# A mixture of experts, attention, and the same mixture again: routing of the first expert stage in five rounds, two of them among the tiles

## The chip, the cores and the metric

The kernel runs on one core of one Trainium2 chip. The metric is the device time of one execution in microseconds (us), the median of several runs. Engines in the profile: PE is TensorE's matrix multiplication (PEld its weight load), DVE is VectorE, ACT is ScalarE, POOL is GpSimd, SP is SyncE, which here only issues DMAs.

## What is computed

4096 tokens (16 sequences of 256) of 256 features pass through three residual steps, each on the layer norm of what came before:

```python
x = x + 0.5 * ffn(layernorm(x))
x = x + attention(layernorm(x))
x = x + 0.5 * ffn(layernorm(x))

# ffn: 8 experts, 2 for each token, hidden width 176
probs = softmax(h @ router_w.T); vals, idx = top_k(probs, 2); vals /= vals.sum()
y_e = (silu(h @ gate_e.T) * (h @ up_e.T)) @ down_e.T      # added with weight vals for the two chosen e
# attention: 16 heads of width 128, causal, all in float32
```

The same expert weights serve both expert stages.

## The kernel before, in words

**Data layout.** A token tile is 128 tokens; there are 32 of them, in 8 groups of four. The residual stays on the chip for the whole time. Float32 products are made of three products of split halves (`three`, L490 to L494): each operand is split into a high part, made by a ScalarE copy, and a low part, made by a VectorE subtraction (`split`, L970; `rows_hi` L809 and `rows_lo` L1196 for a tile's input, `hidden_hi` and `hidden_lo` for its hidden layer).

**First expert stage.** Before the first tile of expert work, all tokens are normalised and routed in four rounds of 8 token tiles (`RB`, `RT`, `RP`). For a round, VectorE makes the statistics (`ln_stats`, L982), POOL the reciprocal root (`ln_rstd`, L1462), VectorE the norm (`ln_norm`, L1000). PE transposes a pair of tiles (`ln_transpose`, L496), ScalarE copies it out (`xnt_copy`, L788), PE makes the router's logits (`router`, L509). Then VectorE finds the two best experts (`topk_a`, L1014), ScalarE takes one exponential (`gap`, L795), VectorE goes on (`topk_b`, L1040), PE counts ranks (`ranks`, L519), and `slots_out` (L1057) gives each token its row in each expert's region of the buffer `x_slots` in DRAM. POOL scatters the normalised rows there, two indirect DMAs for each token tile, 64 in all (`scatter`, L1474). From the fill counts VectorE builds the list of expert tiles in two phases (`list_need`, `list_prefix`, `list_out`, from L1084), each of which SP copies into a table (`tile_list`, L380). The first phase, 24 tiles (`FIRST`, L56), uses the counts after two rounds; the second, the rest of 72 tiles, those after all rounds. The order before the first tile is written out by hand, from L1422 on for VectorE.

**The tile loop.** `ffn_tiles` of each engine (SP L424, PE L597, ScalarE L854, VectorE L1229) runs 72 tiles of 128 rows. SP reads a tile's rows (`load_rows`, L403) into a ring of 4 buffers; PE turns tile i+1 (`turn`, L531, transposes at L538), multiplies gate and up of tile i, turns the hidden layer of tile i-1, and multiplies down for tile i-2. SP reads the first tiles when the first two rounds are scattered, and waits at i = 24 for the second table, for zero rows at each expert's end (`zero_end`, L395) and for all rounds:

```python
if i == FIRST[f]:
    sp.wait_ge(s_list, 32 * (2 * f + 2))
    sp.wait_ge(s_zero, 16 * E * (f + 1) + 32)
    sp.wait_ge(*scattered(RB if f == 0 else RB + G))
```

In the first stage ScalarE stores the results to `y_rows` every second tile (`store`, L839). While tiles run, POOL first finishes the scatters, then splits the attention weights, then gathers the first group's results.

**Attention.** 8 groups of 512 tokens, 16 heads each, 128 heads in one sequence on PE (`head`, L686). In head h PE projects q, k and v of h while it works on the probabilities of h-1 and the output product of h-2 (`project_out`, L675, which needs the split of z by VectorE at L1358). At head 0 the projection of q comes behind the output product, and needs the split of the next group's input (`x_split`, L1299), made by VectorE in head 15. POOL normalises the probabilities (`normalise`, L1531). Beside this, each group finds the rows of the next group's expert results (`rows_find` and `rows_out`, L1174 and L1182, in heads 2 and 3), POOL gathers them from head 3 on (`gather_one`, L1498), and VectorE adds them; and the group before is normalised and routed for the last stage (`attention_group`, L1360).

**Last expert stage.** The same tile loop. Rows come from `x_carry`, with a target index in each; POOL scatters each tile's result to `y_tokens` (`tokens_out`, L1523). SP issues, all in one queue and in this order of iterations, the reads of the tiles, the reads of a group's results (`load_tokens`, L411, two DMAs of 512 KB, at `TOKENS_AT`) and the stores of the output (`store_out`, L419, at `OUT_AT`). A tile's read waits until its ring buffer has been turned and its targets taken by VectorE (`target_of`, L1192). From i = 49 on VectorE adds one token tile of results per iteration (`add_tile`, L1274).

## Time and profile before

| what | us |
|---|---|
| median of 3 runs (1673.98 to 1675.26) | 1674.44 |
| the profiled execution, its own time | 1672.47 |
| its span, first to last instruction | 1670.3 |

| engine | busy us | share of the span | instructions |
|---|---|---|---|
| PE | 1556.0 | 93% | 10304 |
| DVE | 1032.3 | 62% | 3547 |
| ACT | 776.9 | 47% | 2213 |
| POOL | 573.1 | 34% | 852 |

A row of the timeline gives the start, the time and the engine with line and operation; in square brackets stands how long the engine stood idle before it, and what ended that. A row of busy times gives a stretch and its length, the busy time and number of instructions of PE, PEld, DVE, ACT and POOL, PEclk, the busy share of the DMA engines, and GB/s. A row of waits gives who waited for what, us in total, how many times, and the longest. Rows of the chain of waits (start, us, what) are pieces of the one chain that ended last. "SPq" and "ACTq" are the queues in which these engines issue DMAs. PEclk is the clock that PE was granted, 1.00 for 2.4 GHz. A share of busy time says little across stages; the stages are read one by one.

### The profile page before, as it was taken

How to read it: one execution, taken by the hardware profiler on the slowest of the kernel's cores; microseconds unless marked ns; L12 is line 12 of the kernel's file. 1: busy time of each engine (PE TensorE's matmuls, PEld its weight loads, DVE VectorE, ACT ScalarE, POOL GpSimd, SP SyncE). 2: the span in 40 equal slices, each digit the busy share in tenths (PEclk: the TensorE clock that was granted, in tenths of full speed). 3: DMA queues.
4: the chain of work that ended last, by engine and by line, in shares of the span. 5: the costliest groups of instructions: out<-in, count | busy, mean ns of one | idle time of the engine just before them, and what ended most of it. 6: DMA issues, size and time to landing. Idle time of an engine off the chain costs nothing.

```text
span 1670.3 us, 32641 instructions
## 1 busy us (share of the span) xinstructions
PE 1556.0 (93%) x10304; PEld 1423.5 (85%) x10304; DVE 1032.3 (62%) x3547; ACT 776.9 (47%) x2213; POOL 573.1 (34%) x852
## 2 busy tenths in 40 slices
PE   5499999999999999999999999999999999889995
PEld 5489988988898888889888988988898898778984
DVE  6766765665655556555656655565655556667676
ACT  1345554554444444444444444444444455445542
POOL 2766102322333232432333242323334222325432
PEclk9999999999999999999999999999999999989998
DMA  6394532000000000000000000000000011225556
GB/s 246 105 305 138 149 112 97 20 1 1 14 14 20 8 23 4 27 14 14 14 14 20 7 24 10 20 8 20 14 14 20 22 46 31 68 70 156 168 183 226
DMA packets 70879, 102.95 MB, mean 62 GB/s; under 512 B 9149, under 2 KB 58173, under 8 KB 70717
## 3 DMA queue, kind: packets, MB, share of 16 engines
q1 hardware_dynamic: 48252, 56.75, 11.3%
q0 software_dynamic: 12672, 34.69, 6.1%
q10 hardware_dynamic: 9792, 9.44, 1.6%
q8 instruction: 91, 1.49, 0.4%
q14 instruction: 72, 0.58, 0.1%
HBM read 58.56 MB, written 42.28 MB: 60 GB/s over the span
## 4 chain that ended last, share of the span: by engine, by line
PE 74%; DVE 12%; issue 5%; ACT 3%; POOL 2%; DMA 2%; SPq 1%; DVEq 0%; POOLq 0%; ACTq 0%
PE bank L492 16%; PE bank L493 15%; PE bank L494 15%; PE bank L653 6%; PE bank L671 5%; PE bank L660 5%; PE bank L652 3%; PE bank L672 3%; DMA lo_plain<-x_carry 2%; POOL area L1536 2%; PE bank L538 2%; ACT area L884 1%; PE bank L515 1%; PE bank L505 1%; PE bank L568 1%
## 5 line engine op out<-in xcount | busy, mean ns | idle before, releaser
L1536 POOL TENSOR_TENSOR area<-area,rsum 128x128 f32<-128x128 f32 (+1 forms) x512 | 248.7, 506 | 768.4 <-DVE rsum L1325 768.2
L770 ACT ACTIVATE area<-bank 128x512 f32<-128x512 f32 (+1 forms) x528 | 282.9, 538 | 421.2 <-PE bank L494 241.6
L492 PE MATMUL bank<-wall_hi,xhi 128*128 128x256 f32 (+2 forms) x1088 | 357.5, 329 | 4.9 <-DVE xlo L1198 4.3
L884 ACT ACTIVATE area<-area,nmax 128x128 f32<-128x128 f32 (+1 forms) x512 | 228.2, 447 | 276.0 <-DVE nmax L1319 275.9
L1331 DVE COPY area<-bank 128x384 f32<-128x384 f32 x256 | 142.5, 557 | 313.7 <-PE bank L660 311.7
L493 PE MATMUL bank<-wall_lo,xhi 128*128 128x256 f32 (+2 forms) x1088 | 322.6, 297 | 0.0
L494 PE MATMUL bank<-wall_hi,xlo 128*128 128x256 f32 (+2 forms) x1088 | 319.5, 294 | 0.0
L1319 DVE CUSTOM_DVE_ANT_0 area<-bank,causal 128x128 f32<-128x128 f32 (+1 forms) x512 | 162.6, 355 | 109.6 <-PE bank L653 106.6
L492 PEld LDWEIGHTS bank<-wall_hi,xhi 128*128 128x128 f32 (+1 forms) x1088 | 207.3, 191 | 11.7 <-issue 9.8
L492 PE MATMUL bank<-xhi,wall_hi 128*128 128x512 f32 x512 | 213.1, 416 | 2.5 <-DVE xlo L1302 2.5
L493 PEld LDWEIGHTS bank<-wall_lo,xhi 128*128 128x128 f32 (+1 forms) x1088 | 209.7, 193 | 0.1
L494 PEld LDWEIGHTS bank<-wall_hi,xlo 128*128 128x128 f32 (+1 forms) x1088 | 208.2, 191 | 0.0
L494 PE MATMUL bank<-xhi,wall_lo 128*128 128x512 f32 x512 | 202.9, 396 | 0.0
L492 PE MATMUL bank<-wall_hi 128*128 128x256 f32 x512 | 191.1, 373 | 12.6 <-DVE wall_lo L1358 11.7
L493 PE MATMUL bank<-xlo,wall_hi 128*128 128x512 f32 x512 | 201.4, 393 | 0.0
L1336 DVE TENSOR_TENSOR resid<-bank,resid 128x512 f32<-128x512 f32 x256 | 175.6, 686 | 6.6 <-PE bank L494 6.5
L671 PE MATMUL bank<-area 128*128 128x256 f32 x512 | 153.9, 382 | 6.3 <-DVE area L1331 6.1
L653 PE MATMUL bank<-area 128*128 128x256 f32 x512 | 153.4, 381 | 0.0
L493 PE MATMUL bank<-wall_lo,wall_hi 128*128 128x256 f32 x512 | 143.6, 280 | 0.0
L494 PE MATMUL bank<-wall_hi,wall_lo 128*128 128x256 f32 x512 | 143.6, 280 | 0.0
L660 PE MATMUL bank<-ident,area 128*128 128x128 f32 x768 | 127.4, 275 | 12.7 <-POOL area L1536 12.7
L770 ACT ACTIVATE xhi<-bank 128x256 fp32r<-128x256 f32 (+1 forms) x288 | 109.5, 381 | 39.4 <-PE bank L538 36.3
(162 smaller groups left out, 2841.2 us busy)
## 6 DMA issues: line engine op xcount, KB each, us to landing
lo_plain<-ffn_w_dram SPq DMA_DIRECT2D x16, 608.0 KB, 7.5
lo_plain<-x_carry SPq DMA_DIRECT2D x72, 129.0 KB
area<-x_slots SPq DMA_DIRECT2D x72, 128.0 KB
y_rows<-area ACTq DMA_DIRECT2D x36, 256.0 KB, 2.9
resid<-x_dram SPq DMA_DIRECT2D x8, 512.0 KB, 7.1
lo_plain<-qk_w_dram SPq DMA_DIRECT2D x8, 512.0 KB, 5.7
hi_plain<-y_tokens SPq DMA_DIRECT2D x8, 512.0 KB, 5.4
lo_plain<-y_tokens SPq DMA_DIRECT2D x8, 512.0 KB, 5.0
```

The costliest lines, as they stand in the source:

```text
L492: mm(out_, a_hi, b_hi, start=start, stop=False, **kw)
L493: mm(out_, a_hi, b_lo, start=False, stop=False, **kw)
L494: return mm(out_, a_lo, b_hi, start=False, stop=stop, **kw)
L653: mm(s_ps[:, P:3 * P], q_sb[:, o + P:o + S], k_sb[:, o:o + S], start=True, stop=True).then_inc(s_done, 1)
L660: last = nc.tensor.transpose(pt_ps[:, i * P:(i + 1) * P], prob[b][:, i * P:(i + 1) * P], ident[:])
L671: mm(z_ps[:, b * S:(b + 1) * S], v[:, cs:cs + DH], pt_sb[:, 0:S], start=True, stop=False)
L770: copy = lambda o, i: nc.scalar.activation(o, i, ACT.Copy)
L884: nc.scalar.activation(prob[b][:, cs], prob[b][:, cs], ACT.Exp, bias=nmax[:, b, i:i + 1], scale=-1.0, accum_out=psum_e[:, b, i:i + 1]).the ...
L1319: v.tensor_tensor_reduce(out=prob[b][:, cs], in0=s_ps[:, cs], in1=causal[:, ms], scale=-1.0 / DH ** 0.5, scalar=3e38, op0=ALU.add, op1=ALU ...
L1331: v.tensor_copy(pt_sb, pt_ps[:, 0:3 * P]).then_inc(pt_out, 1)
L1336: v.tensor_tensor(r, wo_ps[:], r, ALU.add).then_inc(wo_added, 1)
L1536: p.tensor_tensor(prob[b][:, cs], prob[b][:, cs], rsum[:, b, i:i + 1].to_broadcast([P, w]), ALU.mult).then_inc(norm_done, 1)
```

## The change

Tokens are routed in rounds of 4, 4, 8, 8 and 8 tiles. The first three come before the first expert tile; the logits of the last two are kept in SBUF, and their choice, ranks and slots stand in iterations 0 to 6 and 8 to 14 of the first stage's tile loop. The first phase of the tile list uses the counts after rounds 1 and 2 (8 and 16 token tiles) and lists whole tiles only, in the order in which they fill; SP waits for the first two rounds before tile 0, for the third before tile 8, for all before tile 24. The second phase is built in iterations 16 to 18, and the zero rows move from iterations 4 to 11 to iterations 18 to 21, two in each. The norms of these rounds move from VectorE to ScalarE, as an Identity with scale and bias, for which POOL makes two more small products. In the last stage the ring of reads has 8 buffers, and the reads of results and the stores of the output go to ScalarE's queue, at other iterations. In attention VectorE's split of the next group's input moves to the end of head 15, and the row search to the two heads on either side of a group's start. `early_choice` is `topk_a`, `topk_i` (cut out of `topk_a`) and `topk_b`; `early_slots` is `slots_out`; `keep_logits` copies a round's logits.

```diff
-RB = 4
-RT = ALLT // RB
-RP = RT // 2
+SIZES = (4, 4, 8, 8, 8)
+RB = len(SIZES)
+RT = max(SIZES)
+FROM = tuple(sum(SIZES[:r]) for r in range(RB + 1))
+PAIRS = ALLT // 2
+PART_FROM = (0, 2, 3, RB + B * S // 512 - 1)
...
+RANKS_AT, GAPS_AT = (4, 8, 11), (3, 7, 11)
-TOKENS_AT = (47, 48, 56, 60, 64, 68)
-OUT_AT = (57, 61, 65, 69)
+TOKENS_AT = (45, 46, 54, 58, 62, 66, 70)
+OUT_AT = (54, 58, 62, 66, 70)
+RING = 8
-NEED_LEVELS = (((range(1, 3),), (range(1, 5, 3),)),
+NEED_LEVELS = (((range(2, 4),), (range(1, 6, 4),)),
...
@@ SP, load_rows and ffn_tiles
-                n = f * MT + i
-                if not early(n, UNROLL):
-                    sp.wait_ge(xt_done, n - UNROLL + 1)
-                if f == 1 and i >= UNROLL:
-                    sp.wait_ge(target_done, i - UNROLL + 1)
-                sp.dma_start(xin[f][i % UNROLL], (x_slots, x_carry)[f][bass.ds(row, P), :]).then_inc(s_xin[i % UNROLL], 16)
+                if f == 0:
+                    if i >= UNROLL:
+                        sp.wait_ge(xt_done, i - UNROLL + 1)
+                    sp.dma_start(xin[0][i % UNROLL], x_slots[bass.ds(row, P), :]).then_inc(s_xin[i % UNROLL], 16)
+                else:
+                    if i >= RING:
+                        sp.wait_ge(xt_done, MT + i - RING + 1)
+                        sp.wait_ge(target_done, i - RING + 1)
+                    sp.dma_start(xin[1][i % RING], x_carry[bass.ds(row, P), :]).then_inc(s_carry[i % RING], 16)
...
+                    if f == 0 and i == 8:
+                        sp.wait_ge(*scattered(3))
...
-                    zero_at = (4, 18)[f]
-                    if i == zero_at:
+                    if i == 18:
                         sp.wait_ge(end_done, f + 1)
-                    if zero_at <= i < zero_at + E:
-                        zero_end(f, i - zero_at)
-                    if i == (16, 24)[f]:
+                    if f == 0 and 18 <= i < 18 + E // 2:
+                        zero_end(0, 2 * (i - 18))
+                        zero_end(0, 2 * (i - 18) + 1)
+                    if f == 1 and 18 <= i < 18 + E:
+                        zero_end(1, i - 18)
+                    if i == (22, 24)[f]:
                         tile_list(f, 1)
...
-                    if f == 1 and i in TOKENS_AT:
-                        load_tokens(TOKENS_AT.index(i))
-                    if f == 1 and i in OUT_AT:
-                        store_out(OUT_AT.index(i))
...
-            sp.wait_ge(wo_done, 2 * ((G - 1) * NH + 10))
+            sp.wait_ge(wo_done, 2 * ((G - 1) * NH + 12))
@@ PE
+            def late_route(i):
+                if i in (5, 13):
+                    ranks(3 + i // 8, RT, ln_ps)
@@ ScalarE (load_tokens and store_out are SP's, with act. for sp.)
+            def norm_pair(q):
+                r = max(r for r in range(RB) if FROM[r] <= 2 * q)
+                act.wait_ge(rstd_done, r + 1)
+                act.wait_ge(s_x[q // 2], 16)
+                for t in (2 * q, 2 * q + 1):
+                    last = nc.scalar.activation(xn_all[t], rows(t // TILES, t % TILES * D, D), ACT.Identity, bias=shift_all[:, t:t + 1],
+                                                scale=rstd_all[:, t:t + 1])
+                last.then_inc(xn_done, 1)
...
+                    if f == 0 and i in (2, 10):
+                        gap(3 + i // 8, RT)
...
+                        if i in TOKENS_AT:
+                            load_tokens(TOKENS_AT.index(i))
+                        if i in OUT_AT:
+                            store_out(OUT_AT.index(i))
...
-            for q in range(RB * RP):
+            norm_pair(0)
+            norm_pair(1)
+            for q in range(PAIRS):
                 xnt_copy(q, q % 2, *([(logits_done, q - 1)] if q >= 2 else []))
-                if q > RP and q % RP == 1:
-                    gap(q // RP - 1, RT)
-                if q >= RB * RP - E + 1:
-                    split_ffn(0, (q - (RB * RP - E + 1),))
-            split_ffn(0, (E - 1,))
-            gap(RB - 1, RT)
+                if q + 2 < PAIRS:
+                    norm_pair(q + 2)
+                if q in GAPS_AT:
+                    gap(GAPS_AT.index(q), SIZES[GAPS_AT.index(q)])
+                if q >= PAIRS - E:
+                    split_ffn(0, (q - (PAIRS - E),))
@@ VectorE
+                bound = -half if (f, ph) == (0, 0) else half
...
-                if nxt is not None:
-                    x_split(nxt)
                 if prev2:
                     add_out(H - 2, xg2, 1)
...
                     v.tensor_tensor(zlo, z_ps[:], f32(zhi), ALU.subtract).then_inc(zlo_done, 1)
+                if nxt is not None:
+                    x_split(nxt)
...
-                        if h == 2:
-                            rows_find(0, a + 1)
-                        if h == 3:
-                            rows_out(0, a + 1)
...
                 head(H, a, new=sums)
+                if a + 2 < G:
+                    rows_find(0, a + 2)
                 head(H + 1, a, new=sums, prev=sums)
+                if a + 2 < G:
+                    rows_out(0, a + 2)
...
+            def late_route(i):
+                r = 3 + i // 8
+                if i in (0, 8):
+                    topk_a(r, RT, late_lg[r - 3])
+                if i in (1, 9):
+                    topk_i(r, RT)
+                if i in (3, 11):
+                    topk_b(r, RT, FROM[r])
+                if i in (6, 14):
+                    slots_out(r, RT, FROM[r], ln_ps)
+                if i == 14:
+                    ends_out(0)
+                if i in (16, 17, 18):
+                    (list_need, list_prefix, list_out)[i - 16](0, 1)
...
+            early_stats(0)
+            early_stats(1)
+            early_stats(2)
+            early_choice(0)
+            early_slots(0)
+            early_stats(3)
+            early_choice(1)
+            early_stats(4)
+            early_slots(1)
+            early_choice(2)
+            early_slots(2)
+            list_need(0, 0)
+            list_prefix(0, 0)
+            list_out(0, 0)
+            split(0, FFN_AT[0], FFN_CHUNK, [(c, c) for c in range(4)])
+            keep_logits(0)
+            split(0, FFN_AT[0], FFN_CHUNK, [(c, c) for c in range(4, 7)])
+            keep_logits(1)
+            split(0, FFN_AT[0], FFN_CHUNK, [(7, 7)])
+            ffn_tiles(0)
@@ POOL
+                    p.tensor_scalar(shift_all[:, at:at + nt], mv[:, at:at + nt, 0], -1.0, None, ALU.mult).then_inc(shift_step, 1)
+                    p.tensor_tensor(rstd[:, at:at + nt], veps[:, 0:nt], mhalf[:].to_broadcast([P, nt]), ALU.pow).then_inc(shift_step, 1)
+                    pool.wait_ge(shift_step, 2 * c + 2)
+                    p.tensor_tensor(shift_all[:, at:at + nt], shift_all[:, at:at + nt], rstd[:, at:at + nt], ALU.mult).then_inc(rstd_done, 1)
...
             for r in range(RB):
-                routed(r, RT)
...
+                routed(r, SIZES[r])
+                xn = xn_all[FROM[r]:FROM[r + 1]]
+                half = SIZES[r] // 2
+                scatter(r, range(half), FROM[r], xn)
+                if r < 2:
+                    early_rstd(3 + r)
+                scatter(r, range(half, SIZES[r]), FROM[r], xn)
```


## Rows read from the trace of the kernel before

**Rows 1.** Busy time by stage: the first and the last expert stage.

```profile
84.90:249.20 164.30, 159.60 (x1160) 153.05 (x1160) 113.03 (x337) 92.71 (x290) 62.03 (x53) 1.00 0.56 176
...
1468.90:1654.40 185.50, 170.38 (x1178) 159.70 (x1178) 136.86 (x468) 93.70 (x289) 79.57 (x82) 0.95 0.54 164
```

**Rows 2.** Chain of waits, up to the first tile (start us, us, what).

```profile
73.35 10.68 DVE wall_lo L975 x8
...
84.89 0.70 PE bank L538 x2
```

**Rows 3.** PE's timeline in the attention stage: waits for VectorE's split of z.

```profile
397.52 0.39 PE L492 MATMUL bank<-wall_hi 128*128 128x256 f32 x1 [1.37 <-DVE wall_lo L1358]
...
1301.52 0.39 PE L492 MATMUL bank<-wall_hi 128*128 128x256 f32 x1 [1.36 <-DVE wall_lo L1358]
...
1455.15 0.39 PE L492 MATMUL bank<-wall_hi 128*128 128x256 f32 x1 [0.76 <-DVE wall_lo L1358]
```

**Rows 4.** PE's timeline in attention: first and last of 7 waits for the normalisation.

```profile
289.43 0.55 PE L660 MATMUL bank<-ident,area 128*128 128x128 f32 x3 [1.20 <-POOL area L1536]
...
1192.09 0.55 PE L660 MATMUL bank<-ident,area 128*128 128x128 f32 x3 [1.26 <-POOL area L1536]
```

**Rows 5.** PE's timeline, last stage: turns of tiles 47 and 71.

```profile
1579.52 0.38 PE L538 MATMUL bank<-ident,lo_plain 128*128 128x128 f32 x2
...
1648.10 0.38 PE L538 MATMUL bank<-ident,lo_plain 128*128 128x128 f32 x2
```

**Rows 6.** Waits from 1576 to 1654 us (us in total, times, longest).

```profile
PE bank L538 <- DMA lo_plain<-x_carry: 9.4, 8, 2.5
```

**Rows 7.** VectorE's timeline before the first tile.

```profile
32.22 0.22 DVE L1066 TENSOR_TENSOR lg<-bank,ends 128x64 f32<-128x64 f32 x1 [0.82 <-PE bank L527]
...
33.63 0.17 DVE L1073 CAST slot_u<-lg 128x16 uint32<-128x16 f32 x1
...
65.93 0.15 DVE L1165 TENSOR_SCALAR list_i<-area 128x1 int32<-128x1 f32 x1
```

**Rows 8.** The scatters' line L1478: all of them, and their landing.

```profile
L1478 POOL DMA_INDIRECT x_slots<-hi_plain,slot_u x64: 956/962/1467, 34.8 to 118.1; - x64
...
DMA to landing us min/median/max: 2.4/2.4/3.5
```

**Rows 9.** POOL's timeline: the power of one root, between scatters.

```profile
45.47 1.68 POOL L1472 TENSOR_TENSOR area<-veps,mhalf 128x8 f32<-128x8 f32 x1
```

**Rows 10.** PE's timeline, first stage: turns of tiles 6, 7, 23 and 24.

```profile
98.42 0.38 PE L538 MATMUL bank<-ident,area 128*128 128x128 f32 x2
...
101.02 0.38 PE L538 MATMUL bank<-ident,area 128*128 128x128 f32 x2
...
137.05 0.38 PE L538 MATMUL bank<-ident,area 128*128 128x128 f32 x2
...
139.18 0.38 PE L538 MATMUL bank<-ident,area 128*128 128x128 f32 x2
```

**Rows 11.** Chain of waits, VectorE's split of the hidden layer in iteration 5.

```profile
100.86 0.33 DVE xlo L1210
```

**Rows 12.** Chain of waits, the longest read in the last stage.

```profile
1580.62 7.61 DMA lo_plain<-x_carry
```

**Rows 13.** Busy time and PEclk behind two waits of the last stage.

```profile
1588.00:1592.00 4.00, 3.73 (x15) 3.60 (x16) 1.28 (x4) 1.08 (x3) 0.94 (x1) 0.50 0.21 66
```

**Rows 14.** POOL's timeline in attention: a gather waits for the row search.

```profile
888.75 1.11 POOL L1504 DMA_INDIRECT hi_plain<-y_rows,row_u  x1 [5.86 <-DVE row_u L1190]
```

**Rows 15.** Chain of waits, last stage: VectorE's split of two tiles in a row.

```profile
1596.33 0.34 DVE xlo L1198
...
1598.76 0.34 DVE xlo L1198
```

**Rows 16.** Waits from 1500 to 1540 us.

```profile
PE bank L538 <- DMA lo_plain<-x_carry: 2.7, 5, 0.8
```

**Rows 17.** ScalarE's queue in the first stage: a store.

```profile
101.63 0.37 ACTq L842 DMA_DIRECT2D y_rows<-area  x1
```

More of the change, by code:

```diff
@@ L142, in la_pair @@
 def la_pair(m):
-    return RB * RP if isinstance(m, int) and m == 0 else 4 * m + RB * RP - 2
+    return PAIRS if isinstance(m, int) and m == 0 else 4 * m + PAIRS - 2
 def la_call(m):
@@ L235, in macaron @@
         xin = [[area[:, i * D:(i + 1) * D] for i in range(UNROLL)],
-               [plain[1][:, VO_AT + 4 * VO_CHUNK + i * ROW:VO_AT + 4 * VO_CHUNK + (i + 1) * ROW] for i in range(UNROLL)]]
+               [plain[1][:, CARRY_AT + i * ROW:CARRY_AT + (i + 1) * ROW] for i in range(RING)]]
         hid = [area[:, 1024 + i * FH:1024 + (i + 1) * FH] for i in range(4)]
@@ L292, in macaron @@
         s_zero, end_done = sem("s_zero"), sem("end_done")
-        s_scatter = [sem(f"s_scatter{i}") for i in range(3)]
+        shift_step, late_done = sem("shift_step"), sem("late_done")
+        s_scatter = [sem(f"s_scatter{i}") for i in range(len(PART_FROM))]
         list_step, s_list = sem("list_step"), sem("s_list")
@@ L302, in macaron @@
         s_got_tail = [[sem(f"s_got_tail{i}_{c}") for c in range(2)] for i in range(2)]
+        s_carry = [sem(f"s_carry{i}") for i in range(RING)]
         s_tokens = [sem(f"s_tokens{i}") for i in range(UNROLL)]
@@ L326, in route_at @@
         def route_at(r):
-            return r * route_steps(RT) if isinstance(r, int) and r < RB else RB * route_steps(RT) + (r - RB) * route_steps(TILES)
+            return sum(route_steps(n) for n in SIZES[:r]) + max(0, r - RB) * route_steps(TILES)
         def routed_pairs(r):
-            return r * RP if isinstance(r, int) and r < RB else RB * RP + 2 * (r - RB)
+            return FROM[r] // 2 if r < RB else PAIRS + 2 * (r - RB)
         def stored(engine, f, count):
@@ L347, in half_scattered @@
             part = scatter_part(r)
-            pairs = routed_pairs(r) - (0, routed_pairs(2), routed_pairs(RB + G - 1))[part]
+            pairs = routed_pairs(r) - routed_pairs(PART_FROM[part])
             return s_scatter[part], 16 * (2 * 2 * pairs + TILES)
         def scatter_part(r):
-            return 0 if r < 2 else 1 if r < RB + G - 1 else 2
+            return max(i for i, r0 in enumerate(PART_FROM) if r0 <= r)
         def scattered(r):
-            pairs = routed_pairs(r) - (0, routed_pairs(2), routed_pairs(RB + G - 1))[scatter_part(r - 1)]
+            pairs = routed_pairs(r) - routed_pairs(PART_FROM[scatter_part(r - 1)])
             return s_scatter[scatter_part(r - 1)], 16 * 2 * 2 * pairs
@@ L476, in _ @@
                     tile_list(1, 0)
-            sp.wait_ge(wo_done, 2 * ((G - 1) * NH + 10))
+            sp.wait_ge(wo_done, 2 * ((G - 1) * NH + 12))
             ffn_tiles(1)
-            for g in range(len(OUT_AT), G):
-                store_out(g - 0)
-                if g + 2 < G and g + 2 >= len(TOKENS_AT):
-                    load_tokens(g + 2)
             sp.wait_ge(s_out, 16 * G)
@@ L786, in split_vo_first @@
                 copy(wall[0][:, VO_AT:VO_AT + VO_CHUNK], raw_first).then_inc(split_hi, 1)
+            def norm_pair(q):
+                r = max(r for r in range(RB) if FROM[r] <= 2 * q)
+                act.wait_ge(rstd_done, r + 1)
[4 more added lines that the diff above has]
+                last.then_inc(xn_done, 1)
             def xnt_copy(q, half, *used):
@@ L842, in store, with load_tokens, store_out @@
                 act.dma_start(y_rows[i * P:(i + 2) * P, :].rearrange("(t p) d -> p t d", p=P), y_pair[u // 2]).then_inc(s_y[u // 2], 16)
+            def load_tokens(g):
+                tokens_stored(act, enough(g))
+                if g >= 2:
+                    act.wait_ge(add_step, 2 * TILES * (G + g - 1))
+                for c in range(2):
+                    r0 = TRASH + c * B * S + g * GT
+                    act.dma_start(got_tokens[g % 2][c], y_tokens[r0:r0 + GT, :].rearrange("(t p) d -> p t d", p=P)).then_inc(s_got_tail[g % 2][c], 16)
+            def store_out(g):
+                act.wait_ge(add_step, 2 * TILES * (G + g + 1))
+                act.dma_start(out[g * GT:(g + 1) * GT, :].rearrange("(t p) d -> p t d", p=P),
+                             resid[:, g * GC:(g + 1) * GC].rearrange("p (t d) -> p t d", t=TILES)).then_inc(s_out, 16)
             def last_route(i):
@@ L877, in ffn_tiles @@
                     store(f, MT - 2, 2)
+                else:
+                    for g in range(len(OUT_AT), G):
+                        store_out(g)
+                        if len(TOKENS_AT) <= g + 2 < G:
+                            load_tokens(g + 2)
             def exps(H, b):
@@ L1000, in ln_norm @@
             def ln_norm(q0, c, pairs, xg, xn, free=(), at=0):
[L1002 removed]
+                mv, rstd = mv_at, rstd_at
                 dve.wait_ge(rstd_done, c + 1)
@@ L1100, in list_need @@
                     m = len(part)
-                    step(v.scalar_tensor_tensor(out=upto[:, at:at + m, :], in0=ends[:, part.start:part.stop:part.step, :], scalar=half,
+                    step(v.scalar_tensor_tensor(out=upto[:, at:at + m, :], in0=ends[:, part.start:part.stop:part.step, :], scalar=bound,
                                                 in1=start.unsqueeze(1).to_broadcast([P, m, E]), op0=ALU.add, op1=ALU.subtract))
```

131 lines of the change are left out of this document (62 added, 69 removed).

## The prediction

> **What bounds the kernel now.** I read the busy times by stage first. TensorE (PE) is the bound in both expert stages, but not equally: they run the same 72 tiles, and the first takes 164.3 us, the last 185.5 [rows 1]. The 21 us between them are waits. Then the chain of waits up to the first tile: before PE can start at 84.89 us, VectorE (DVE) has to route all 32 tiles of tokens and then split the expert weights, 10.68 us that end at 84.03 [rows 2]. Then PE's idle rows in the attention stage: PE is hardly ever idle there, but two waits come back once a group, at the same two heads [rows 3, 4]. Last, PE's tiles in the last stage and the reads that it waits for [rows 5, 6].
>
> **The change, part by part.** I make the sum against the profiled execution, 1672.47 us (its span is 1670.3 us; the rest lies around it). The median of the runs shown, 1674.44 us, is 1.97 us above it, and I add that at the end.
>
> **Start of the first stage.** Rounds of 8, 8, 8, 8 tiles become 4, 4, 8, 8, 8, and the choice of experts of the last two moves in among the tiles. The list's last instruction started at 65.93, the splits at 73.35 [rows 2, 7]: the 7.2 us between them were the last round, and they go. Against that, the list itself moves. The first scatters start earlier, since two pairs of tiles and not four stand before them. But the reciprocal roots of the last two rounds now stand on POOL behind four scatters each, and a scatter costs 1.27 us (64 started between 34.8 and 118.1; 83.3 us, less 3 for the root between them, by 63) [rows 8]; with the root's 1.68 us [rows 9] and three small POOL operations that is nearly 8 us each time, and ScalarE's norms, so PE, so the next `gap` and the next choice wait for it. Laid out one behind the other, this gives a list that ends some 1 us later than now. The bounds are 5 us earlier (no wait on the roots) and 6 us later (both in full, nothing won by the small rounds). Two copies of logits add 0.5 us. First tile: 84.9 - 7.2 + 1 + 0.5 = 79.2 us, **5.7 us earlier**. The norms that DVE loses cost ScalarE time that PE's transposes hide while nothing waits for a root.
>
> **Tile 24.** SP's queue still reads tile 24 only when every round has been scattered. Now the last scatter starts at 118.1 us and tile 24 is turned at 139.18 [rows 8, 10], over 15 us to spare. In the new order round 3 gets its slots in iteration 6, round 4 in iteration 14. On DVE that is behind the split of the hidden layer, which ended 2.8 us after the next tile's turn (98.42 and 101.19 us for iteration 5) [rows 10, 11], and slots_out takes 1.6 us (32.22 to 33.80) [rows 7]. Tile 7 was turned 16.1 us after the first (101.02 and 84.89), and tiles 7 to 24 took 38.2 us, 2.24 each [rows 2, 10]. With 1.5 us for inserted choices and ranks, round 3's slots are there at 79.2 + 17.6 + 4.4 = 101.2, and its 16 scatters run from 102 to 123. Round 4's slots, eight tiles and 2 us of inserted work on, come at about 121; POOL takes them at 123, issues the last at 142.4, and that lands in 2.4 to 3.5 us [rows 8], at 145. For the read behind it I take 3.5 us, the longest landing of as many rows, between 2.4 and the 7.6 us of the worst read [rows 8, 12]: tile 24 at 149 us, where it was 139.2. The **stall** is 15 us, and 10 us are left of it behind the early start. Such a wait also drops PE's clock: from 1588 to 1592 us, behind two long waits, the granted clock was 0.50, 1.2 of 2.4 GHz [rows 13]; 2 us for that. What the inserted work costs PE before tile 24 the stall covers; with no stall it would cost 4 us. First stage: **+12 us**. Bounds: -6 (POOL is ready in time, the early start is left) and +17 (no early start either).
>
> The zero rows at each expert's end move to iterations 18 to 21, behind round 4's slots. SP waits there with the reads of tiles 19 to 23 behind it, so part of the stall will show at those tiles; round 4's scatters still end last. The gathers of the first group wait for tiles and move with them.
>
> **Attention.** The split of the next group's input moves behind the split of z in head 15. PE waited 1.37 us for z there, 7 times; at the end of the last group, without that split, the same wait is 0.76 [rows 3]. Gain 0.61 x 7 = 4.3 us. The moved split is due when PE has finished the output product that starts in the same moment: covered, and if not, it gives the 4.3 back. The row search moves nearly two heads ahead. POOL stood 5.86 us in its queue for the result [rows 14], the normalisation behind it, and PE waited 1.26 us for that at the next head (1.20 in the first group), 7 times [rows 4]: 8.7 us, as the result will be there over a head before. Sum **-13 us** (bounds -9 and -15; beyond those nothing of PE's time is touched).
>
> **Last stage.** The ring of reads goes from 4 to 8; token reads and output stores go from SP's queue to ScalarE's. From tile 47 to tile 71 the stage takes 68.6 us for 24 tiles [rows 5], with 9.4 us of waits for reads [rows 6]. DVE alone needs 2.43 us a tile once it adds results [rows 15], and PE's pace is 2.13 (137.05 to 139.18) [rows 10]: 2 x 2.13 + 22 x 2.43 = 57.7, so 10.9 us can go. From 1500 to 1540 there are 2.7 us more of such waits [rows 16]. ScalarE pays 0.37 us for a DMA [rows 17]; it gets 19 in the loop (14 reads, 5 stores) in 7 iterations, mostly in its idle time: 1.5 us lost (0 to 7). **-12 us** (bounds -5 and -14). The tail behind PE's last tile stays: the last tokens still have to land, be read, added and stored.
>
> Sum: +12 - 13 - 12 = **-13**; 1672.5 - 13 + 2 = **1661 us**.
>
> **A rule against the queue change.** The worst read took 7.61 us [rows 12]; in SP's order it stands behind four token reads (iterations 47 and 48). The Trainium skill (DMA: Bandwidth & Descriptors, Issuing engines are not separate DMA queues) says that DMAs run on the same 16 engines whichever engine starts them, and that starting them from several saves only the sequencer's time. By that the reads would stay as slow beside the token reads, and the second rival would hold unless the ring covers it; no row here shows the two on different queues. The ring is the reason for my number: six tiles of 2.4 us ahead cover 7.6 us, where two did not.
>
> **Rivals.**
> *No stall at tile 24* (0.17): the last rounds' slots or scatters come sooner than I count. Against it stands 1.27 us a scatter, one behind the other. The first stage then gives 5 us: 1644 us.
> *The reads stay late* (0.10): token reads and tile reads slow each other down in the engines. Against it: DMA moved 164 GB/s in this stage and 176 in the first, where no read was late [rows 1]. The last stage gives nothing: 1673 us.
> *The start does not move* (0.08), so that the change does not do what it says: the roots keep ScalarE, and so the list, as long as the last round did. Tile 24 comes 5.7 us later: 1667 us.
> *ScalarE stops at its own DMAs* (0.10), the other side. It issues in order, and in 7 iterations of the last stage it waits for DVE's sums or for tokens with tanh and the copies of the next tiles behind it. Two tiles' time lost at each (the sum, then the refilled chain), 4.9 us, is 34 us: 1695 us, slower. It decides from 13 / 7 = 1.9 us a place. Against it: the sums asked for are two iterations old, and in the first stage ScalarE issued a store every second tile beside PE at full pace [rows 17].
>
> **How the numbers follow.** Forecast 0.55. A measurement here tells about 0.2%, 3.3 us. Faster: forecast, no stall, no earlier start, and part of the late reads, 0.83. Same 0.07, slower 0.10. The forecast's own bounds are 1650 to 1671; the range goes down to 1647, into the case without stall, and up to 1672; left out are the slow case and the far end of that one.
>
> **What would show it.** Right: first tile near 79 us; POOL idle between about 80 and 101 us and scattering until 143; PE waiting for reads of tiles 19 to 24; 0.7 us in place of 1.37 and no 1.26 us waits in attention; a last stage of about 173 us with no wait of 2 us for a read. Wrong: tile 24 on time, PE waiting for ScalarE after its DMAs, or a new wait for the next group's input.

## The result and the profile after

The changed kernel takes 1652.23 us in the median of 4 runs (1649.26 to 1654.70), the kernel before 1674.85 us in 4 runs beside it: a ratio of 0.9861 with a 95% interval of 0.984 to 0.9882. Measured a second time (e9 below) the ratio was 0.9862 (0.9844 to 0.988). The forecast was 1661 us, so about 9 us of gain were not counted. The profiled execution shown here took 1653.01 us (span 1651.0 us); its span is 19.3 us shorter than that of before (1670.3).

By stage, first the busy times of the two expert stages, in the columns of [rows 1] and up to the same points of the work:

```profile
78.10:257.60 179.50, 166.47 (x1192) 158.88 (x1192) 121.46 (x419) 93.66 (x292) 69.65 (x62) 0.97 0.53 167
1459.90:1634.60 174.70, 166.54 (x1174) 155.60 (x1174) 135.61 (x466) 90.86 (x289) 78.09 (x82) 0.98 0.53 165
```

The first stage went from 164.3 to 179.5 us, the last from 185.5 to 174.7. The first starts earlier and ends later. To see where, PE's timeline of the first stage (the first tile, and tiles 18 to 25; the last row is tile 71):

```profile
78.11 1.11 PE L539 MATMUL bank<-ident,area 128*128 128x128 f32 x4 [8.48 <-DVE wall_lo L1023]
...
120.51 0.38 PE L539 MATMUL bank<-ident,area 128*128 128x128 f32 x2
...
126.86 0.47 PE L539 MATMUL bank<-ident,area 128*128 128x128 f32 x1 [4.04 <-DMA area<-x_slots]
...
135.50 0.44 PE L539 MATMUL bank<-ident,area 128*128 128x128 f32 x2 [1.48 <-DMA area<-x_slots]
...
145.56 0.44 PE L539 MATMUL bank<-ident,area 128*128 128x128 f32 x2 [3.42 <-DMA area<-x_slots]
...
148.79 0.42 PE L539 MATMUL bank<-ident,area 128*128 128x128 f32 x1
...
249.43 0.38 PE L539 MATMUL bank<-ident,area 128*128 128x128 f32 x2
```

The first tile is turned at 78.11 us (84.89 before [rows 2]). Tile 24 is turned at 145.56 (139.18 [rows 10]), behind three waits for reads, at tiles 19, 21 and 24. Tile 71 follows at 249.43; in the trace of before it was turned at 241.07. So the stage starts 6.8 us sooner and ends 8.4 us later. The chain of waits says what tile 24 waited for:

```profile
137.63 0.96 POOL x_slots L1567
138.90 3.90 DMA x_slots<-hi_plain,slot_u
143.53 1.98 DMA area<-x_slots
145.56 0.44 PE bank L539 x2
```

POOL's last scatter, 3.9 us until it had landed, 2.0 us for the read behind it, PE. POOL's timeline shows why the last scatter is that late, and SP's queue why tile 19 waited before:

```profile
99.70 0.96 POOL L1567 DMA_INDIRECT x_slots<-hi_plain,slot_u  x1 [17.73 <-DVE slot_u L1127]
...
138.90 0.96 POOL L1567 DMA_INDIRECT x_slots<-hi_plain,slot_u  x1 [0.30 <-issue]
142.86 1.04 POOL L1677 CAST wall_hi<-lo_plain 128x1024 fp32r<-128x1024 f32 x1 [3.00 <-DMA x_slots<-hi_plain,slot_u]
```

```profile
108.69 2.45 SPq L418 DMA_DIRECT2D area<-x_slots  x2
118.86 2.32 SPq L410 DMA_DIRECT2D x_slots<-causal  x2
121.22 1.50 SPq L385 DMA_DIRECT2D lo_plain<-qk_w_dram  x1
122.90 0.34 SPq L418 DMA_DIRECT2D area<-x_slots  x1
```

POOL stood idle for 17.73 us until round 3's slots were there, and then issued 32 scatters in a row, one every 1.27 us. SP issued nothing from 111 to 118.86 us: behind the read of tile 18 it waited for the ends that come with round 4's slots, and the read of tile 19 stands behind two zero rows and a piece of the QK weights, at 122.90.

In attention, the two places that [rows 3, 4] show, in PE's timeline; for the second one also the head ahead of it, before and after:

```profile
1292.61 0.39 PE L489 MATMUL bank<-wall_hi 128*128 128x256 f32 x1 [0.78 <-DVE wall_lo L1412]
```

```profile
882.95 0.55 PE L660 MATMUL bank<-ident,area 128*128 128x128 f32 x3 [0.20 <-POOL area L1536]
...
890.93 0.55 PE L660 MATMUL bank<-ident,area 128*128 128x128 f32 x3 [1.26 <-POOL area L1536]
```

```profile
881.29 0.54 PE L668 MATMUL bank<-ident,area 128*128 128x128 f32 x3
...
887.84 0.38 PE L668 MATMUL bank<-ident,area 128*128 128x128 f32 x2
```

The wait for z is 0.78 us where it was 1.36 or 1.37. The wait for the normalisation is gone, and so is a short one at the head before it (882.95 in the trace of before). Between the turns of a head and the next, more went than those waits: from 882.95 to 890.93 ([rows 4] has the same wait in two other groups) 7.98 us became 6.55 (881.29 to 887.84), that is 1.43 for a wait of 1.26. From z's wait in one group to that in the next, a group took 150.67 us on average before (397.52 to 1301.52, six groups [rows 3]) and 148.01 now (404.55 to 1292.61).

In the last stage no tile waits for a read any more. PE's longest entry among the waits from 1559 to 1634 us (us in total, times, longest; compare [rows 6]), then its turns of tiles 47 and 71 (compare [rows 5]):

```profile
PE bank L489 <- DVE xlo L1253: 3.2, 4, 1.5
```

```profile
1568.43 0.38 PE L539 MATMUL bank<-ident,lo_plain 128*128 128x128 f32 x2
...
1628.26 0.38 PE L539 MATMUL bank<-ident,lo_plain 128*128 128x128 f32 x2
```

Those 24 tiles take 59.8 us, 68.6 before. What is left comes from ScalarE, in its timeline at iteration 54 of the last stage:

```profile
1589.13 0.94 ACTq L872 DMA_DIRECT2D hi_plain<-y_tokens  x2
1590.12 1.97 ACTq L876 DMA_DIRECT2D out_dram<-resid  x1
1592.19 0.38 ACT L782 ACTIVATE xhi<-bank 128x256 fp32r<-128x256 f32 x1 [2.83 <-PE bank L539]
```

Two token reads and a store take it from 1589.13 to 1592.09 us, and the next tile's copy stands behind them. PE then waits 1.48 us for VectorE's split of that tile. At the other four such places the store's issue took 0.5 to 0.7 us; at one of them, iteration 66, PE waited 1.17 us.

Put together from the first turn and the last one of each stage (tile 71 to the first tile of the next):

| part | before | changed | difference | forecast |
|---|---|---|---|---|
| first tile | 84.89 | 78.11 | -6.8 | -5.7 |
| first to last tile, first stage | 156.2 | 171.3 | +15.1 | +17.7 |
| to the last stage's first tile | 1227.8 | 1210.4 | -17.4 | -13 |
| first to last tile, last stage | 179.2 | 168.4 | -10.8 | -12 |
| tail | 22.2 | 22.7 | +0.5 | 0 |

The parts that several kernels below share in the same form differ between their profiles by up to 3 us (attention from 1209.8 to 1212.9, the last stage from 167.2 to 170.5), so a difference of a microsecond in one of them says little.

### The profile page after: what moved, and what is told of

Its sections match the earlier page's. It is cut to its first block, busy times and chain, and to the rows that moved or that the text cites. A ratio compares the mean times of both kernels' runs of the same rounds, so it can differ in the third digit from the quotient of the medians.

```text
span 1651.0 us, 32687 instructions
## 1 busy us (share of the span) xinstructions
PE 1554.6 (94%) x10304; PEld 1425.5 (86%) x10304; DVE 1018.8 (62%) x3532; ACT 792.1 (48%) x2246; POOL 574.9 (35%) x864
## 4 chain that ended last, share of the span: by engine, by line
PE 78%; DVE 8%; issue 6%; POOL 4%; ACT 3%; DMA 1%; SPq 0%; DVEq 0%; ACTq 0%; POOLq 0%
PE bank L489 17%; PE bank L490 16%; PE bank L491 16%; PE bank L661 6%; PE bank L679 6%; PE bank L668 5%; PE bank L660 3%; PE bank L680 3%; POOL x_slots L1567 2%; PE bank L539 1%; PE bank L512 1%; ACT area L930 1%; PE bank L502 1%; PE bank L569 1%; DVE resid L1316 1%
## 5 line engine op out<-in xcount | busy, mean ns | idle before, releaser
L1375 DVE CUSTOM_DVE_ANT_0 area<-bank,causal 128x128 f32<-128x128 f32 (+1 forms) x512 | 162.8, 355 | 103.9 <-PE bank L661 98.9
L489 PEld LDWEIGHTS bank<-wall_hi,xhi 128*128 128x128 f32 (+1 forms) x1088 | 207.6, 191 | 20.9 <-issue 18.8
```

Source lines behind the costliest of these rows:

```text
L489: mm(out_, a_hi, b_hi, start=start, stop=False, **kw)
L1375: v.tensor_tensor_reduce(out=prob[b][:, cs], in0=s_ps[:, cs], in1=causal[:, ms], scale=-1.0 / DH ** 0.5, scalar=3e38, op0=ALU.add, op1=ALU ...
```

## The experiments

All ratios are to the kernel before, run beside each on the same chip, with 95% intervals. First the parts of attention, each put alone into the kernel before.

**The row search alone** (e1).

```diff
-                        if h == 2:
-                            rows_find(0, a + 1)
-                        if h == 3:
-                            rows_out(0, a + 1)
...
                 head(H, a, new=sums)
+                if a + 2 < G:
+                    rows_find(0, a + 2)
                 head(H + 1, a, new=sums, prev=sums)
+                if a + 2 < G:
+                    rows_out(0, a + 2)
...
```

At the end of the diff the search for group 1 moves in the same way, to heads 0 and 1.

> The kernel before with one edit: the row search of the next group two heads earlier. My theory, from the trace of the changed kernel: a group's period in attention fell from 150.67 to 148.01 us, more than its two waits; around the wait for the normalisation PE loses 0.65 us more than the 1.26 us that the wait's own row shows (a short wait at the head before, and a slower start behind it). This edit alone then gives 7 x 1.9 = 13.4 us (about 1661 us). First rival, the prediction as written: the row alone, 7 x 1.25 = 8.7 us (1666). Second rival: the wait turns up at another place, and under 3 us are won.

Measured: 1660.2 us against 1674.56, ratio 0.992 (0.9905 to 0.9935): 13.4 us by the ratio (11 to 16 by its interval), 14.4 by the medians. The wait at both heads is gone and none has come in its place. The row alone (8.7 us) is too little. In the trace of before VectorE's first steps of the search ran at head 2 (877.41 to 878.04 us), ahead of the statistics of the same head (from 878.21); POOL's root for these started at 880.68, and the normalisation behind it at 881.92: the short wait at 882.95.

**The split of the next input alone** (e2).

```diff
-                if nxt is not None:
-                    x_split(nxt)
                 if prev2:
                     add_out(H - 2, xg2, 1)
...
                     v.tensor_tensor(zlo, z_ps[:], f32(zhi), ALU.subtract).then_inc(zlo_done, 1)
+                if nxt is not None:
+                    x_split(nxt)
```

> The kernel before with one edit: the split of the next group's input behind the split of z. Theory: 7 x 0.59 = 4.1 us faster (about 1670.5), PE's wait for z 0.78 instead of 1.37. Rival: the moved split is late for the next group's products and gives the 4.1 back; no change, and a new wait of PE on that split.

Measured: 1669.83 us, ratio 0.9975 (0.9965 to 0.9984), 4.2 us by the ratio; z's wait is 0.78 to 0.79 us. As expected.

Then the two parts of the last stage, again each alone in the kernel before. **The ring alone** (e3): `RING = 8` with its own buffers and semaphores as in the change's diff, `load_tokens` and `store_out` left in SP's queue at (47, 48, 56, ...) and (57, 61, ...).

> The kernel before with the ring of reads of the last stage at 8 tiles, token reads and stores still on SP's queue at their old places. The prediction's reason (the ring): nearly all of the last stage's 10.3 us, no read is waited for (1664 to 1666). Rival (the queue): SP stops in order at a token read or a store whose sum is not there yet, the reads behind it stay late however long the ring, and under 4 us are won (1671 or more).

**The queue alone** (e4): `load_tokens` and `store_out` on ScalarE at the change's places, the ring still of 4.

> The kernel before with token reads and stores on ScalarE's queue, the ring still 4. The prediction's reason (the ring): the reads still stand 2 to 4 tiles ahead only and slow down beside the token reads; 0 to 3 us won. Rival (the queue): once nothing stands before them on SP, four tiles of lead are enough; 7 to 10 us won (1665 to 1668). Third: ScalarE's own waits at its DMAs cost more without the ring, and it is slower.

Measured: the ring alone 1668.43 us, 0.9963 (0.9949 to 0.9976), 6.2 us; the queue alone 1676.11 us, 1.0007 (0.9996 to 1.0019), nothing. The last stage's waits, of the ring alone and then of the queue alone, and for the ring alone SP's own waits from 1560 us on (us in total, times, longest):

```profile
PE bank L549 <- DMA lo_plain<-x_carry: 7.5, 8, 1.3
```

```profile
PE bank L517 <- DMA lo_plain<-x_carry: 11.1, 11, 2.4
PE bank L471 <- DVE xlo L1199: 5.9, 8, 1.9
```

```profile
SPq L421 <- DVE resid L1271: 23.9, 4, 9.8
SPq L428 <- DVE resid L1271: 7.5, 4, 6.7
```

So neither part does it alone. With the token reads on another queue the tile reads are nearly as late as before (11.1 us of waits; 12.0 in the trace of before), and the waits for VectorE's split, with ScalarE at its DMAs ahead of it, grow from 2.1 us to 5.9. One tile read stands in e4's chain of waits; ScalarE had issued four token reads from 1580.51 to 1583.63 us:

```profile
1583.66 6.77 DMA lo_plain<-x_carry
```

6.77 us, where the one in [rows 12] took 7.61 and the read of tile 24 in the changed kernel's first stage 1.98. The Trainium skill (DMA: Bandwidth & Descriptors, Issuing engines are not separate DMA queues) says that DMAs run on the same 16 engines whichever engine starts them; this row agrees. With the ring alone, SP stands 23.9 us at token reads whose buffer waits for VectorE's sums (L421 waits for `resid`), and the ring runs dry behind them. Both together give 10.8 us from the stage's first tile to its last in the profiles (10.3 with the tail), and 9 to 12 by e5 below, if the parts add up (27.8 us less 14.4 and 4.7 of e1 and e2 by the medians, 29.3 less 13.4 and 4.2 by the ratios). Where SP's order holds the reads, the ring is used up; where the queue is free but the ring short, the slow reads show.

Next the first stage. **The old first stage under the changed rest** (e5): the kernel before with the diffs of e1 to e4 together.

> The changed kernel with the first stage's routing undone (four rounds of 8 tiles before the first tile, norms on VectorE); attention and last stage as changed. Theory: the five rounds cost more at tile 24 than the early start gives; from the two profiles tile 71 of the first stage is turned 8.4 us later in the changed kernel (249.43 and 241.07). So this one is 8 us faster than the changed kernel: about 1644 to 1647. Rival: the early start pays in full and the stall is made up elsewhere; then this is 7 us slower than the changed kernel, 1659.

Measured: 1645.97 us, 0.9825 (0.9808 to 0.9843). Against the changed kernel's 0.9861 and 0.9862 that is 6 us in its favour; the intervals touch, but the profiles say the same (tile 71 at 242.09 us in place of 249.43). So the five rounds cost the changed kernel more than the early start gives.

**The late rounds sooner** (e6), **the roots sooner** (e7), **both** (e8), each in the changed kernel. The first diff is VectorE's part of e6 (PE's `ranks` move to iterations 2 and 6, ScalarE's `gap` to 0 and 4), the second is POOL's, e7.

```diff
             def late_route(i):

-                r = 3 + i // 8
-                if i in (0, 8):
+                r = 3 + i // 4
+                if i in (0, 4):
                     topk_a(r, RT, late_lg[r - 3])
-                if i in (1, 9):
                     topk_i(r, RT)
-                if i in (3, 11):
+                if i in (1, 5):
                     topk_b(r, RT, FROM[r])
-                if i in (6, 14):
+                if i in (3, 7):
                     slots_out(r, RT, FROM[r], ln_ps)
...
```

```diff
             for r in range(RB):
                 routed(r, SIZES[r])
                 xn = xn_all[FROM[r]:FROM[r + 1]]
-                half = SIZES[r] // 2
+                half = 1 if r == 0 else 0 if r == 1 else SIZES[r] // 2
                 scatter(r, range(half), FROM[r], xn)
                 if r < 2:
                     early_rstd(3 + r)
```

The two waits that e7 is about stand in ScalarE's timeline of the changed kernel; they are for POOL's last step of the root:

```profile
34.78 1.09 ACT L806 ACTIVATE hi_plain<-resid,area 128x256 f32<-128x256 f32 x2 [6.06 <-POOL area L1559]
...
52.04 1.09 ACT L806 ACTIVATE hi_plain<-resid,area 128x256 f32<-128x256 f32 x2 [8.55 <-POOL area L1559]
```

> The changed kernel with the last two rounds' slots in iterations 3 and 7 in place of 6 and 14, nothing else moved. Theory (the stall is POOL's 17.7 us of idle time in front of 32 scatters): round 3's slots come at about 89 us, scatters run to 130, tile 24 is turned at about 135 in place of 145.56, and the kernel is 8 to 11 us faster than the changed one (1641 to 1644). Rival: the two zero rows an iteration on SP's queue, from iteration 18, or the reads themselves set tile 24; then under 3 us are won.

> The changed kernel with the reciprocal roots of the last two rounds on POOL ahead of the scatters they stood behind (two scatters ahead of the first one, none of round 1 ahead of the second). Theory: ScalarE's waits of 6.1 and 8.6 us for those roots held PE, so the list, so the first tile; first tile at about 69 us in place of 78.11, slots of round 3 and tile 24 as much earlier: 7 to 9 us faster (1643 to 1645). Rival: PE's 16 pairs or the weights' splits are next in line and the first tile moves by under 3 us.

> The changed kernel with both: roots ahead of the scatters, and the last two rounds' slots in iterations 3 and 7. Theory: first tile at about 69 us, scatters done by 124, tile 24 at 127: 17 to 20 us faster than the changed kernel (1632 to 1635). Rival: POOL, whose 64 scatters of 1.27 us are then back to back, is the bound; tile 24 is turned at 130 or later and under 15 us are won.

Measured: e6 1650.7 us, 0.9864 (0.9842 to 0.9886); e7 1648.44, 0.9841 (0.9823 to 0.9858); e8 1646.0, 0.9831 (0.9814 to 0.9848). Each gained less than expected. By the ratio e6 is no faster than the changed kernel (0.9861 and 0.9862), the outcome in number that its rival had; its profiled run is its fastest, 1648.13 us, and two of the four took 1653. The intervals of e7 and e8 overlap with the changed kernel's. So what each edit did is read from the stage itself, in PE's timelines:

| kernel | first tile | tile 24 | tile 71 |
|---|---|---|---|
| before | 84.89 | 139.18 | 241.07 |
| changed | 78.11 | 145.56 | 249.43 |
| e5 old first stage | 85.19 | 140.20 | 242.09 |
| e6 late rounds sooner | 78.41 | 141.12 | 244.83 |
| e7 roots sooner | 70.85 | 137.35 | 241.94 |
| e8 both | 71.22 | 139.50 | 242.97 |
| e10 round 3 ahead | 77.97 | 134.17 | 237.48 |

From tile 24 on all take 102 to 105 us, so tile 24 sets the stage. The theory of e7 held in the stage: the first tile came 7.3 us sooner, and so did tile 24 and tile 71 (8.2 and 7.5); of this the medians show 4; in e7's profile attention took 2.5 us and the last stage 1.7 us more than in the changed kernel's, within the spread of these parts. Of e6, my theory fell by half in the stage (tile 24 4.4 us sooner, where 10.6 were expected): the choices were packed into the first eight tiles, and there they cost PE itself. PE turned tile 4 at 89.64 (86.80 in the changed kernel) and tile 8 at 102.84 (96.74); round 3's scatters started at 94.76 us and not at 89. In e8 the same shows as a wait:

```profile
79.78 0.42 PE L489 MATMUL bank<-wall_hi,xhi 128*128 x1 [2.27 <-DVE xlo L1253]
```

Behind such waits the granted clock fell too: to 0.50 (1.2 of 2.4 GHz) from 100 to 102 us in e6 and from 94 to 96 in e8, where it was 1.00 from 82 to 98 in the changed kernel. A choice among the tiles isn't free for PE: spread over 16 tiles its cost lay inside the stall, packed into 8 it took the place of half of it.

**Round 3 ahead** (e10), with the changed kernel measured again beside it (e9). VectorE's order before the first tile:

```diff
             list_out(0, 0)
+            early_choice(3)
+            early_slots(3)
-            split(0, FFN_AT[0], FFN_CHUNK, [(c, c) for c in range(4)])
-            keep_logits(0)
-            split(0, FFN_AT[0], FFN_CHUNK, [(c, c) for c in range(4, 7)])
-            keep_logits(1)
+            split(0, FFN_AT[0], FFN_CHUNK, [(c, c) for c in range(7)])
+            keep_logits(0)
```

With it go the roots of e7; round 4 alone stays among the tiles, its slots in iteration 6.

> The changed kernel itself once more, beside the next one on the same chip, since the two variants of its first stage differed from it by less than their profiles did. Ratio to before 0.986 if the first measurement stands; up to 0.988 if its few runs were good ones.

> The changed kernel with the roots ahead of the scatters and with round 3 routed in full before the first tile, so that only round 4 stays among the tiles (slots in iteration 6). Theory (what costs is the gap between POOL's scatters, and each choice of 8 tiles moved among the tiles costs PE as well): first tile at 76 us, 5 later than with the roots alone; POOL has no gap before round 4, is done by 117, tile 24 is turned at 130 with no wait for a read; tile 71 of the first stage at 232 to 235 in place of 249.4, so 14 to 17 us faster than the changed kernel (1635 to 1638). Rival (PE, not POOL, now sets the stage: every variant ended its first stage near 242): tile 71 stays at 240 or later, 8 us won at most.

Measured: the changed kernel 1652.39 us, 0.9862 (0.9844 to 0.988); round 3 ahead 1641.75 us, 0.9805 (0.9786 to 0.9823). That is 10.6 us faster than the changed kernel, with intervals apart, and 34 us faster than the kernel before. It has the lowest time of all kernels here; over e5, with the old first stage, it gains some 3 us by the ratios, and those intervals overlap. 14 to 17 us were expected: the first tile came 2 us later than expected, tile 24 4 us and tile 71 2.5 us or more (237.48 for 232 to 235). What it was built on held: POOL's gap before the last round is 2.50 us where it was 17.73, and the two waits left at tiles 20 and 21 are 0.76 and 0.98 us.

**The zero rows sooner** (e11), and on top of it **the stores apart** (e12).

```diff
-                    if i == 18:
+                    if i == (12, 18)[f]:
                         sp.wait_ge(end_done, f + 1)
-                    if f == 0 and 18 <= i < 18 + E // 2:
-                        zero_end(0, 2 * (i - 18))
-                        zero_end(0, 2 * (i - 18) + 1)
+                    if f == 0 and 12 <= i < 12 + E:
+                        zero_end(0, i - 12)
```

```diff
-OUT_AT = (54, 58, 62, 66, 70)
+OUT_AT = (56, 60, 64, 68)
```

> The kernel of the last run with the zero rows at the experts' ends one an iteration from iteration 12, in place of two an iteration from 18. Theory: SP's queue, two zero rows of 0.95 us each ahead of a read, is what PE still waits for at tiles 20 and 21 and behind them (tile 19 to tile 25 takes 17.3 us where six tiles at 2.13 take 12.8); about 3 us faster (1638 to 1639). Rival: those tiles wait for the scatters, which end at 119; no change.

> The kernel of the last run with the output stores of the last stage two iterations later, so that ScalarE issues them apart from the token reads. Theory: ScalarE's three issues in one place (1.5 us and more) delay the next tile's copy, PE waits for VectorE behind it; 2 us of such waits go, but one store more is left for the tail: 0 to 2 us faster. Rival: the issues lie in ScalarE's idle time and the waits are VectorE's own pace; no change, or slower by the later store.

Measured: e11 1658.93 us, 0.991 (0.9895 to 0.9924), 17 us slower than e10; e12 1655.0 us, 0.9891 (0.9873 to 0.9909). My theory of e11 fell. A zero row an iteration gave SP a read only every 2.7 us (tiles 13 to 20, 101.66 to 120.31), slower than PE's 2.13, and tile 17 waited 1.75 us. At tile 21 that had cost 1.9 us (128.93 in place of 127.03); above all it put VectorE's list for the later tiles (iteration 18) 4 us later, beside POOL's split of the QK weights. VectorE's timeline of e11, and POOL's of the same microseconds:

```profile
128.01 0.18 DVE L1196 TENSOR_TENSOR area<-area 128x16 f32<-128x16 f32 x1
128.22 2.23 DVE L1197 TENSOR_TENSOR area<-area 128x16 f32<-128x16 f32 x1
130.48 0.94 DVE L1198 SCALAR_TENSOR_TENSOR area<-area,ends 128x16 f32<-128x16 f32 x1
...
131.68 2.19 DVE L1205 SCALAR_TENSOR_TENSOR area<-area,iota 128x16 f32<-128x16 f32 x1
133.90 0.94 DVE L1206 SCALAR_TENSOR_TENSOR area<-iota,area 128x16 f32<-128x16 f32 x1
...
137.31 0.15 DVE L1217 TENSOR_SCALAR list_i<-area 128x1 int32<-128x1 f32 x1
```

```profile
128.03 2.39 POOL L1677 TENSOR_TENSOR wall_lo<-lo_plain,wall_hi 128x1024 fp32r<-128x1024 f32 x1
130.36 1.03 POOL L1675 CAST wall_hi<-lo_plain 128x1024 fp32r<-128x1024 f32 x1
131.47 2.36 POOL L1677 TENSOR_TENSOR wall_lo<-lo_plain,wall_hi 128x1024 fp32r<-128x1024 f32 x1
133.78 1.03 POOL L1675 CAST wall_hi<-lo_plain 128x1024 fp32r<-128x1024 f32 x1
```

and the same instruction in e10, 2.5 us before POOL began that work:

```profile
124.29 0.18 DVE L1198 TENSOR_TENSOR area<-area 128x16 f32<-128x16 f32 x1
```

A product or sum of 16 columns took 2.23 us in place of 0.18. Each of the long ones ends with POOL's instruction (130.45 and 130.42, 131.42 and 131.39). The list took 10.9 us (127.59 to 138.44) where e10 needed 2.6, PE waited 9.7 us for a split behind it, and tile 22 was turned 13.7 us after tile 21. Tile 71 was turned at 251.23 us, 13.7 later than in e10; by the spans the kernel is 18.8 us longer, the rest of it in attention and the last stage (2.2 and 2.6 us). That POOL's instructions held VectorE's is read from where they end and from e10; no run moves POOL's split away with all else kept. The stores apart won 3 to 4 us over e11, but the intervals overlap and kernels with the same last stage differed nearly as much there (167.9 us in e10 and 170.5 in e11 from its first to its last tile; 166.3 in e12): it stays open. With the zero rows as in e10 the stores apart were not tried.

## Why the prediction came out as it did

**What bounds the kernel** was read rightly, and the waits were found where they were looked for; the sizes missed in all three stages, in attention by a wrong reason. The sum said -13 and the profiles say -19.3: 3.6 us more from the first stage, 4.4 more from attention, 1.7 less from the last stage with the tail. The other 2.8 us of the miss is where each profiled execution lies to its median (1.97 us below, carried along as +2, and for the changed kernel 0.8 above).

**Start.** 78.11 for 79.2 us. The last round's 7.2 us went as said; the list, for which 1 us more was taken, ended where it had (its last instruction started at 66.11 us, 65.93 before). That the roots would hold ScalarE was seen, with both waits; that it was worth removing, e7 showed (7.3 us).

**Tile 24.** The mechanism held: POOL idle, 32 scatters in a row, a read behind the last. The size was off by 3.4 us (145.56 for 149). Round 3's scatters began at 99.70 and not at 102: the first tile came 1.1 us sooner, and the inserted work cost less (tile 7 was turned 16.5 us after the first tile, 17.6 were taken). From there the last scatter started 39.2 us later, 31 steps of nearly 1.27, where the prediction has 40.4; round 4's slots were in time, as it said. Landing and read took 6.7 us, 6.6 were taken. The clock behind such a wait fell as in [rows 13]:

```profile
127.00:131.00 4.00, 4.00 (x17) 3.88 (x18) 1.68 (x5) 1.08 (x3) 3.08 (x4) 0.50 0.89 286
...
146.00:149.00 3.00, 3.00 (x15) 2.88 (x15) 1.43 (x4) 1.08 (x3) 2.92 (x3) 0.58 0.30 100
```

The columns are those of [rows 1]. At 0.50 for 4 us and 0.58 for 3, PE did some 2 and 1.3 us less work than at 1.00 (an estimate from these two rows). The first stretch lies ahead of tile 24, whose time the scatters set, so only the second lengthens the stage: from tile 24 to tile 71 it took 103.9 us, 101.9 before. Of those 2 us the clock is 1.3; 2 were taken for it. The zero rows did show at tiles 19 to 21, as the prediction had it. First stage: +8.4 for +12.

**Attention.** The step that failed in size: the wait for the normalisation at 8.7 us. Its own row was taken for the whole price. The trace and e1 showed 13 to 14: with the search went the short wait at the head before, and some 0.2 us at each of the two stops that no row calls idle (1.43 us for a wait of 1.26). What PE does in those 0.2 us stays open. z's wait was right (4.2 for 4.3). All in all -17.4, beyond the bound of -15, whose reason (nothing else of PE's time is touched) was wrong.

**Last stage.** -10.8 for -12, and -10.3 with the tail. The reads' waits are gone; tiles 47 to 71 gave 8.8 us of the 10.9 that were counted there. ScalarE's issues cost more than 1.5 us: at iterations 54 and 66 PE waited 1.48 and 1.17 us behind them. The ring was given as the reason for the number; e3 and e4 show that it gives 6.2 us alone, and that the queue change, worth nothing alone, gives the rest on top.

**The rivals.** No stall at tile 24: not in the changed kernel, but e10 comes near it and gains 10.6 us, where the rival said 17. Late reads: true with a ring of 4 (e4); the ring of 8 covers them. The start that doesn't move: no. ScalarE at its own DMAs: the place was right, the price was 1.5 and 1.2 us at two of seven places and not 4.9 at each; the waits for sums were covered.

## What to carry to other kernels

Routing a part of the tokens later lets the first tile start sooner, but the work that a later tile needs in full (here 64 scatters, one behind the other) is then started later too: look for the idle time of the engine that issues it, and leave among the tiles only what it can take without a gap. A longer ring gives its full worth only if nothing in the same queue stops in order (alone it gave 6.2 us here, with the second queue some 10); a second queue helped here only with a ring long enough for the slowest read. Price a wait by the period of the loop with and without it, not by its own row.

## What was not expected of the hardware

VectorE's small instructions with two operands in SBUF took up to 2.23 us in place of 0.18 while POOL worked on weights in SBUF, each until POOL's instruction ended; one with a single operand took 0.15 beside it (137.31 us) and splits that read PSUM 0.42 as ever (138.48), though a cast of 8 columns took 1.59 (142.51). The Trainium skill (SBUF — State Buffer, SBUF: two separate sides) says that VectorE and GpSimd share a pair of ports, which one of them holds for its whole instruction, and it counts VectorE instructions with two SBUF inputs among those that ask for it. The trace of e11 agrees for these (2.23, 0.94 and 2.19 us, each to the end of POOL's instruction); why the cast with its single operand waited too wasn't found. The issue of a 512 KB store by ScalarE took 0.38 to 1.97 us at different places of one run; what makes it long wasn't found.
